# Two expert layers: the gated product in PSUM, a third gate/up bank, and earlier loads and splits of the second layer's experts

**Profiler page.** One profiled execution on the slowest core, in us unless ns is written; L12 is line 12 of the kernel. 1 busy time (PEld: TensorE's weight loads), 2 busy tenths in 40 slices (PEclk: granted clock), 3 DMA queues, 4 the chain that ended last, 5 costly groups with the idle time before them and its releaser, 6 DMA issues. The chain is left out here.

```text
span 575.9 us, 8231 instructions
## 1 busy us (share of the span) xinstructions
PE 420.0 (73%) x2477; PEld 278.9 (48%) x2506; DVE 434.8 (76%) x836; ACT 207.1 (36%) x467; POOL 257.9 (45%) x183
## 2 busy tenths in 40 slices
PE   0847767667768655429992698898988699999880
PEld 0735544444445433415661574345955365666550
DVE  0287689999999996607773935877799998888882
ACT  1522357334523300115652151232344154455440
POOL 0079903544445569171223799936057801111120
PEclk9977796877878887559997689989699599999996
DMA  8985630000000001534111575461373221111003
GB/s 213 295 301 164 251 99 1 1 0 0 2 0 0 2 0 55 216 91 166 57 40 57 149 265 185 160 231 39 102 288 102 72 59 55 32 39 41 24 15 106
DMA packets 26945, 57.18 MB, mean 99 GB/s; under 512 B 4592, under 2 KB 15888, under 8 KB 26640
## 3 DMA queue, kind: packets, MB, share of 16 engines
q1 hardware_dynamic: 16208, 42.07, 22.0%
q10 hardware_dynamic: 8400, 9.89, 6.4%
q0 software_dynamic: 2304, 4.80, 2.6%
HBM read 50.10 MB, written 10.42 MB: 105 GB/s over the span
## 5 line engine op out<-in xcount | busy, mean ns | idle before, releaser
L398 PE MATMUL ps<-big 128*128 (+7 forms) x1333 | 259.5, 334 | 66.3 <-DVE big L1252 17.5
L398 PEld LDWEIGHTS ps<-big 128*128 128x128 bf16 (+3 forms) x1361 | 140.6, 114 | 139.9 <-issue 55.8
L1098 POOL TENSOR_TENSOR big<-big 128x1152 f32<-128x1152 f32 x23 | 60.4, 2625 | 80.6 <-DVE big L1232 78.1
L1043 POOL TENSOR_TENSOR big<-big 128x1536 bf16<-128x1536 f32 (+3 forms) x34 | 74.8, 2200 | 47.0 <-DMA big<-in_ex 40.7
L1079 POOL DMA_INDIRECT by_token<-big,tag_to x28 | 28.1, 1003 | 131.2 <-DVE big L1309 88.2
L1232 DVE TENSOR_TENSOR_SCAN big<-big 128x1152 f32<-128x1152 f32 x24 | 85.5, 3564 | 0.0
L398 PE MATMUL ps<-big,ident 128*128 128x288 f32 x192 | 71.2, 530 | 18.8 <-POOL big L1098 14.0
L937 ACT ACTIVATE big<-ps 128x256 f32<-128x256 f32 x87 | 33.4, 384 | 97.3 <-PE ps L398 76.4
L398 PEld LDWEIGHTS ps<-big,ident 128*128 128x128 f32 x192 | 47.0, 256 | 37.8 <-POOL big L1098 18.3
L871 ACT ACTIVATE big<-big,negA 128x280 f32<-128x280 f32 x96 | 42.8, 517 | 56.0 <-DVE big L1232 56.0
L914 ACT ACTIVATE big<-ps 128x512 bf16<-128x512 bf16 x87 | 51.8, 596 | 4.8 <-PE ps L609 4.8
(11 more groups left out here) (154 smaller groups left out, 442.7 us busy)
## 6 DMA issues: line engine op xcount, KB each, us to landing
big<-in_ex SPq DMA_DIRECT2D x9, 768.0 KB, 4.9
land<-in_ex SPq DMA_DIRECT2D x18, 384.0 KB, 3.1
big<-in_ex SPq DMA_DIRECT2D x9, 576.0 KB, 6.5
big<-in_ex SPq DMA_DIRECT2D x8, 512.0 KB, 8.0
land<-in_ex SPq DMA_DIRECT2D x16, 256.0 KB, 2.7
big<-sorted ACTq DMA_DIRECT2D x31, 129.0 KB, 2.1
big<-in_ex SPq DMA_DIRECT2D x8, 384.0 KB, 8.1
sorted<-in_blank SPq DMA_DIRECT2D x1, 2709.0 KB, 10.4
```

What stands on the lines that cost most here:

```text
L398: return nc.tensor.matmul(o_, l, r, start=start, stop=stop)
L1043: link(PV.tensor_tensor(wpair[L][:, e, lo:hi, 0], wf32[L][:, e, lo:hi], wpair[L][:, e, lo:hi, 1], ALU.subtract))
L1098: PV.tensor_tensor(w, w, Cb[:, q * QUAD:(q + 1) * QUAD, :], ALU.mult).then_inc(sem("prod_done"), 1)
```

**Timings so far.**

| what | value |
|---|---|
| time, median of 3 | 576.81 us |
| the profiled execution's span | 575.9 us |
| VectorE busy | 434.8 us (76%), 836 instructions |
| TensorE matmul busy | 420.0 us (73%) |
| GpSimd busy | 257.9 us (45%) |
| ScalarE busy | 207.1 us (36%) |
| GpSimd subtraction of whole parts, L1043, all forms | x34, 74.8 us, mean 2200 ns |
| bf16 half, L1348, both layers | x87, 33.0 us, mean 379 ns |
| low half, L1350, both layers | x87, 42.5 us, mean 489 ns |
| clamp of up, L1336 | x63, 26.5 us, mean 421 ns |

**Reference program.**

```python
# layer 0: 8 experts, hidden 512, each token goes to its best one
oe  = silu(xe @ w1[e]) * (xe @ w2[e]) @ w3[e]
out = out.astype(bfloat16) * max_prob
# layer 1: 8 experts, hidden 768, each token goes to two; one shared expert sees all
gate = jnp.minimum(xf @ W1, 10.0)
up   = jnp.clip(xf @ W3, -10.0, 10.0)
y    = silu(gate) * up @ W2
```

**Modification.** In both layers the product of Silu(gate) and up is written into the up half of its own PSUM bank, and VectorE reads it from there for the two halves; in layer 1 Silu is also written in place. In layer 1 gate/up goes round three banks (0, 1, 7) instead of two. TensorE waits for the low half of the bank's former chunk before it writes the bank again. In layer 0 reading the tags of a tile and weighing its rows move from VectorE to ScalarE. The whole parts of layer 1's first six experts are all loaded before the landing parts, each expert with a semaphore of its own, and GpSimd splits them one part after each of layer 0's twelve scatters; the rest of the splits begins after the normalization, not after the additions ahead of it. Semaphores of the two layers' routing are merged.

```diff
+        def whole_of(L, e):
+            if L == 0:
+                return f"ld_ex{e % 4}", 32 * (e // 4 + 1)
+            return f"ld_ex{e % 6}", 32 * (1 + e // 6) + (64 if e % 6 < 4 else 0)
+        def gu_bank(L, par, c):
+            return (0, 1, 7)[c] if L == 1 else (LAYERS[L].chunks * par + c) % 2
...
             sp.wait_ge(sem("mo_mm"), NT)
-            load_experts(1, range(early))
+            for e in range(early):
+                load_whole(1, e)
             clear(1)
+            for e in range(early):
+                load_landing(1, e)
...
                 def gate_up(n, par, c, e):
-                    ge(pe, sem(f"silu_done{L}"), q - 1)
-                    ge(pe, sem(f"up_done{L}"), q - 1)
-                    o_ = ps[:, r, 0:2 * CHUNK]
+                    ge(pe, sem(f"h_split{L}"), q - 1 - L)
+                    if L == 1 and isinstance(n, int) and q == 2:
+                        pe.wait_ge(sem("slots"), 2)
+                    o_ = ps[:, gu_bank(L, par, c), 0:2 * CHUNK]
...
+                def read_tags(n, par):
+                    act.wait_ge(sem(f"tx_mm{L}"), n + 1)
+                    ge(act, sem(f"tag_moved{L}"), n - (lay.first + 1))
+                    nc.scalar.activation(tags[:, par, :], t.xt[:, par, ROW:TAGGED].bitcast(F32),
+                                         ACT.Copy).then_inc(sem(f"tag_read{L}"), 1)
+                def weigh(n, par):
+                    act.wait_ge(sem("o_rounded"), n + 1)
+                    nc.scalar.activation(t.ot[:, par, :], rounded[:, par, :], ACT.Copy,
+                                         scale=tag_w[:, par:par + 1]).then_inc(sem("o_done0"), 1)
...
-                        nc.scalar.activation(t.gs[:, r, :], ps[:, r, 0:CHUNK], ACT.Silu).then_inc(sem(f"silu_done{L}"), 1)
+                        nc.scalar.activation(t.gs[:, r, :] if L == 0 else gate, gate,
+                                             ACT.Silu).then_inc(sem(f"silu_done{L}"), 1)
...
             for n in range(L0.tiles):
                 place(0, n, n % 2)
+                if n < 2 * early:
+                    split(1, n // 2, [n % 2])
...
-            pool.wait_ge(sem("h_new"), 3 * NT)
-            for e in range(SPLIT_ATTN):
+            pool.wait_ge(sem("ln_xn"), 3 * NT)
+            for e in range(early):
+                split(1, e, (2, 3))
+            for e in range(early, SPLIT_ATTN):
                 split(1, e)
...
-                            V.scalar_tensor_tensor(t.hf[:, r, :], t.gs[:, r, :], SILU_LIMIT, t.up[:, r, :], ALU.min,
+                            V.scalar_tensor_tensor(up_ps, gate, SILU_LIMIT, t.up[:, r, :], ALU.min,
                                                    ALU.mult).then_inc(sem(f"h_made{L}"), 1)
...
-                            V.tensor_tensor(t.hf[:, r, :], up_ps, t.gs[:, r, :], ALU.mult).then_inc(sem(f"up_done{L}"), 1)
+                            V.tensor_tensor(up_ps, up_ps, t.gs[:, r, :], ALU.mult).then_inc(sem(f"h_made{L}"), 1)
...
-                        V.tensor_copy(t.hb[:, r, 0, :], t.hf[:, r, :]).then_inc(sem(f"h_high{L}"), 1)
+                        V.tensor_copy(t.hb[:, r, 0, :], up_ps).then_inc(sem(f"h_high{L}"), 1)
-                        V.tensor_tensor(t.hb[:, r, 1, :], t.hf[:, r, :], t.hb[:, r, 0, :],
+                        V.tensor_tensor(t.hb[:, r, 1, :], up_ps, t.hb[:, r, 0, :],
                                         ALU.subtract).then_inc(sem(f"h_split{L}"), 1)
```

More of the change, by code:

```diff
@@ L335, in load_whole @@
                 dst = wf32[L][:, e, :]
-                done = sem(f"ld_ex{(L * E + e) % 4}")
+                done = sem(whole_of(L, e)[0])
                 sp.dma_start(dst[:, 0:lay.a], src[:, 0:lay.a]).then_inc(done, 16)
@@ L545, in route @@
                                   k == 0, k == KC - 1)
-                last.then_inc(sem(f"route_mm{L}"), 1)
+                last.then_inc(sem("route_mm"), 1)
             def rank(L):
-                pe.wait_ge(sem(f"chosen{L}"), 1)
+                pe.wait_ge(sem("chosen"), L + 1)
                 c = chosen[:].rearrange("p n e -> p (n e)")
@@ L557, in rank @@
                     last = mm(r[:, NT * E:], tri[:, 1, :], c[:, i * E:(i + 1) * E], i == 0, i == NT - 1)
-                last.then_inc(sem(f"rank_mm{L}"), 1)
+                last.then_inc(sem("rank_mm"), 1)
             def experts(L):
@@ L590, in gate_up @@
                 def gate_up(n, par, c, e):
-                    q, r = CH * n + c, (CH * par + c) % 2
+                    q = CH * n + c
                     if c == 0:
                         ge(pe, sem(f"xT_done{L}"), n + 1)
-                    ge(pe, sem(f"silu_done{L}"), q - 1)
-                    ge(pe, sem(f"up_done{L}"), q - 1)
-                    o_ = ps[:, r, 0:2 * CHUNK]
+                    ge(pe, sem(f"h_split{L}"), q - 1 - L)
+                    if L == 1 and isinstance(n, int) and q == 2:
+                        pe.wait_ge(sem("slots"), 2)
+                    o_ = ps[:, gu_bank(L, par, c), 0:2 * CHUNK]
                     for k, (xk, part) in enumerate(split):
@@ L647, in experts @@
                 if L == 0:
-                    pe.wait_ge(sem("te_ready0"), 1)
+                    pe.wait_ge(sem("te_ready"), 1)
                     for n in range(lay.tiles):
@@ L651, in experts @@
                 else:
-                    pe.wait_ge(sem("rows1"), 1)
+                    pe.wait_ge(sem("rows"), 2)
                     warm(0, 22)
@@ L658, in step @@
                     if isinstance(n, int) and n == lay.first and L == 1:
-                        pe.wait_ge(sem(f"te_ready{L}"), 1)
+                        pe.wait_ge(sem("te_ready"), L + 1)
                     if isinstance(n, int):
@@ L929, in experts @@
                 turned_x(0, 0)
+                if lay.first == 0:
+                    read_tags(0, 0)
                 load_next(0, 0)
@@ L934, in step @@
                         q, r = CH * n + c, (CH * par + c) % 2
+                        gate = ps[:, gu_bank(L, par, c), 0:CHUNK]
                         act.wait_ge(sem(f"gu_mm{L}"), q + 1)
-                        ge(act, sem(f"h_split{L}"), q - 1)
-                        nc.scalar.activation(t.gs[:, r, :], ps[:, r, 0:CHUNK], ACT.Silu).then_inc(sem(f"silu_done{L}"), 1)
+                        if L == 0:
+                            ge(act, sem(f"h_split{L}"), q - 1)
+                        nc.scalar.activation(t.gs[:, r, :] if L == 0 else gate, gate,
+                                             ACT.Silu).then_inc(sem(f"silu_done{L}"), 1)
                         if c == 0 and not (isinstance(n, int) and n == lay.tiles - 1):
                             turned_x(n + 1, 1 - par)
+                            if not isinstance(n, int) or n + 1 >= lay.first:
+                                read_tags(n + 1, 1 - par)
+                        if L == 0 and c == 1 and not (isinstance(n, int) and n < 2):
+                            weigh(n - 2, par)
                         if not isinstance(n, int) or q >= 2:
@@ L950, in experts @@
                 if L == 0:
+                    for n in range(lay.tiles - 2, lay.tiles):
+                        weigh(n, n % 2)
                     for par in range(2):
@@ L1011, in _ @@
             act.wait_ge(sem("cleared1"), 16)
-            act.wait_ge(sem("rows1"), 1)
+            act.wait_ge(sem("rows"), 2)
             in_row = tl[1].row[:, :, 0:ROW].bitcast(F32)
@@ L1036, in split @@
                 nonlocal pieces
-                lay, n = LAYERS[L], L * E + e
+                lay = LAYERS[L]
                 for part in parts:
                     if part < 2:
-                        pool.wait_ge(sem(f"ld_ex{n % 4}"), 32 * (n // 4 + 1))
+                        name, landed = whole_of(L, e)
+                        pool.wait_ge(sem(name), landed)
                         lo, hi = ((0, lay.a), (lay.a + lay.b, lay.cols))[part]
@@ L1061, in sort @@
                 pool.wait_ge(sem(f"cleared{L}"), 16)
-                pool.wait_ge(sem(f"rows{L}"), 1)
-                pool.wait_ge(sem(f"slots{L}"), 1)
+                pool.wait_ge(sem("rows"), L + 1)
+                pool.wait_ge(sem("slots"), L + 1)
                 for k in range(lay.top):
@@ L1284, in rows @@
                 V.tensor_copy(r[:, :, D:half_row], r[:, :, P:D])
-                V.tensor_copy(r[:, :, half_row + D:ROW], r[:, :, half_row + P:half_row + D]).then_inc(sem(f"rows{L}"), 1)
+                V.tensor_copy(r[:, :, half_row + D:ROW], r[:, :, half_row + P:half_row + D]).then_inc(sem("rows"), 1)
             def experts(L, between=None):
@@ L1306, in made @@
                     if shared_tile:
-                        last = V.tensor_copy(o_, out_ps)
+                        V.tensor_copy(o_, out_ps).then_inc(sem(f"o_done{L}"), 1)
                     elif L == 1:
-                        last = V.tensor_scalar(o_, out_ps, tag_w[:, par:par + 1], None, ALU.mult)
+                        V.tensor_scalar(o_, out_ps, tag_w[:, par:par + 1], None, ALU.mult).then_inc(sem(f"o_done{L}"), 1)
```

(33 more changed lines are left out.)

**After the run.** New time over old: 1.038, so slower.

The changed kernel takes 596.7 us (median of four runs, 596.09 to 599.31) against 576.85 us (median of four runs of the kernel before): 1.038 times as long, 95% interval 1.031 to 1.045. It is slower, where faster was forecast.

A forecast was written before the change was run, and what follows sets the result against it. From 418 us VectorE and TensorE alternate as the limit, VectorE setting the pace in the shared tiles. The terms -12.0 + 1.7 - 3 - 7.4 - 2 + 2.2 + 2.5 + 0.5 sum to -17.5, so 559 us, range 547 to 570.

The forecast's parts named there:

- the weighing on ScalarE: Layer 0: weighing a tile's rows on ScalarE instead of VectorE was to add 0.5 us.
- the splits: Layer 0: the split between the last two scatters was to delay the last scatter by about 2.2 us.
- the early loads: First layer's sort and first row loads: six experts' whole parts (8 MB) loading together were to add perhaps 2.5 us.
- cast and low half: Layer 1's shared tiles: with the product in PSUM, GpSimd's splits no longer slow these two VectorE operations, 12.0 us off.
- the slower cast: Layer 1's 15 shared chunks: the cast at 425 instead of 309 ns gives 1.7 us back; the loop's idle absorbs it.
- The normalization: Between the layers: splits wait for six normalizing operations, which fall from 9.26 to 1.9 us, 7.4 us off.
- The third bank: Layer 1: removes TensorE's wait for the clamp L1336; half of VectorE's 6.1 us idle behind it, 3 us, gained.
- Attention: Attention between the layers: lighter GpSimd work there may give 2 us, an estimate.
- the strongest way to be slower: Loads and splits stall layer 0's tiles, PSUM operands slow VectorE, loop loses 0.2 us a chunk: about 585 us; slower 0.07.

**Why the prediction was wrong.**

The main cause of the slowdown is a wait, not work: reading a tile's tags (two numbers a row: weight and destination) was moved to ScalarE, in front of its copy of the turned halves of the product. ScalarE takes its instructions in order, and the tag read may not start before VectorE has used the former tags, at the end of the new chunk. So once a tile the copy comes late and TensorE stands behind it. In ten routed tiles ScalarE waited 16.8 us for the tags and TensorE 11.2 us for the copy. With the tag read alone put back on VectorE the kernel fell from 596.7 to 577.0 us and the routed tiles from 107.6 to 89.0 us; with the tag read alone moved to ScalarE in the old kernel it rose from 575.5 to 601.9 us (one run); with the read left on ScalarE but moved behind the copies it took 568.3 us (one run). The Trainium skill says that ScalarE's queue is strict FIFO (PSUM — Partial Sum Buffer, Engine vs sequencer instructions); the trace agrees: the halves were turned by 526.63 us, and ScalarE, idle for 1.58 us, copied them at 528.78, behind the tag read.

**The step that failed.** The prediction charged 0.5 us for the weighing on ScalarE and, without a reason, nothing for the tag read. It never asked what each moved operation waits for and what stands behind it in ScalarE's queue. The tag read's price was about 20 us. Two further terms were too small, the splits and the early loads: of the 38 us between the 559 us forecast and the 596.7 measured, the tag read makes up about 20, the splits 10 and the loads 6. These are estimates from the runs and stages below; the parts overlap in layer 0, where the tag read alone added 8.8 us to the old kernel's tiles but its return took only 2.1 us off the changed kernel's.

**The splits between layer 0's scatters: mis-sized.** The prediction charged them 2.2 us, one split ahead of the last scatter, and nothing for the others. They cost 12.6 us: with both ScalarE moves undone the kernel took 574.5 us with the splits there and 561.8 without them. The gap ahead of the last scatter grew by 2.7 us (4.06 against 1.34), near what was charged; the ten gaps before it by 1.0 us each. A scatter, its landing, the tags, the rounding, the weighing and the next scatter form one loop that sets layer 0's pace: 3.9 us a tile without splits in these ten gaps, 4.8 with them. In the tile that was followed, VectorE's copy of the tags, which meets GpSimd's reads, took 1.09 instead of 0.17 us, and the scatter started 0.76 instead of 0.27 us after the weighing. The two were not varied one by one. GpSimd's idle time between scatters, 2.7 us and more before the change, was not free.

**The early loads: right in kind, too small.** 2.5 us were allowed for 8 MB of weights sharing the DMA engines with the sort; it was 8.5 (11.8 to 20.3 us from the sort's first scatter to the first turn of a tile's x). In that stretch the DMA engines moved 399 GB/s, busy all the time, where before the change it was 74 GB/s at a busy share of 0.26. Held back until after the sort, the loads gave most of it back there and took it from the next tiles' rows: 578.0 us, against 577.0 without the hold.

**The weighing on ScalarE** was priced at 0.5 us. With the tags on VectorE, putting it back too took layer 0's tiles from 69.5 to 67.4 us; in the whole time the intervals overlap (1.004, 0.999 to 1.009, and 0.997, 0.993 to 1.001, of the kernel before), so its price is small there and not settled. What it costs without the splits was not tried.

**What was right.** The prediction held that VectorE's cast and low half, which read SBUF, are slowed by GpSimd's splits, and that with the product in PSUM they are not. VectorE's groups before the change in the stretch with the last two splits, 438 to 470 us:

```profile
L1350 DVE TENSOR_TENSOR big<-big 128x256 bf16<-128x256 f32 x11 | 10.2, 927 | 0.4
L1348 DVE CAST big<-big 128x256 bf16<-128x256 f32 x11 | 9.9, 899 | 0.4
L1341 DVE SCALAR_TENSOR_TENSOR big<-big 128x256 f32<-128x256 f32 x10 | 6.0, 600 | 0.3
L1336 DVE TENSOR_SCALAR big<-ps 128x256 f32<-128x256 f32 x10 | 4.1, 414 | 0.0
```

And after it, 430 to 476 us, with the same two splits:

```profile
L1382 DVE CAST big<-ps 128x256 bf16<-128x256 f32 x22 | 9.3, 425 | 0.8
L1384 DVE TENSOR_TENSOR big<-ps,big 128x256 bf16<-128x256 f32 x22 | 9.3, 424 | 0.8
```

The prediction took 12.0 us off for the two operations and gave 1.7 back for the slower cast, 10.3 together, and the stage up to the first routed scatter fell by 10.3 us. The mechanism is right, the exact match partly luck: the product itself, L1341, also read SBUF alone and was slowed, 600 ns against 425 in the undisturbed loop, about 1.8 us that the sum left out. That PSUM alone did this was not tried by itself; the third bank and Silu in place came with it. The Trainium skill says that a VectorE instruction with two SBUF inputs contends with a GpSimd instruction that reads SBUF, that one in a two-port mode contends with GpSimd, and that one outside those modes with at most one SBUF input does not (SBUF — State Buffer, Who interferes with whom). This trace agrees: the low half took 927 ns with two SBUF inputs, 424 with one. The Trainium skill also says that fp32 from PSUM gets no faster mode than the single rate (VectorE: DVE Perf Modes, Why PSUM operands drop a tier); the trace agrees: the undisturbed cast went from 309 to 424 ns, as the prediction had taken from the 425 ns of the clamp, which read PSUM already.

The normalization shrank as forecast: its six operations take 1.79 us instead of 9.26, where 1.9 had been expected. Of these 7.5 us only 5.2 reached the stage, as something else now ends last: the normalization is done at 345.17 us, but the turns of its results start only at 346.44, behind 32 matmuls that TensorE runs for warming. The third bank was to give 3 us; the routed tiles gained 1.2 us in all with the tags on VectorE (89.0 us against 90.3), the slower cast included. Before the change TensorE had waited only 3.8 us for the clamp in the routed loop; 5.7 of the 6.1 us of idle time that the prediction halved lie behind ScalarE's Silu. Attention gave 5.3 us where 2 were guessed; 3.0 of them go with TensorE's clock, which the sum did not have (below).

The prediction named, as the strongest way to be slower, that loads and splits stall layer 0 while PSUM operands slow every VectorE operation, to about 585 us. Its first half came true; its second did not: with the tag read back on VectorE and the product still in PSUM a routed tile takes 6.17 us, against 6.23 before.

Put together: without the tag read, the weighing and the splits in layer 0 the rest of the change takes 561.8 us, 0.977 of the kernel before (0.971 to 0.984), close to the 559 that was forecast for the whole. That is partly luck: the loads cost more than the sum allowed and the third bank gave less, while attention gave more. The forecast had the main gains and missed what moved work would hold up.

**What to carry to other kernels.**

Before an operation is moved to an idle engine, list what it waits for and what stands behind it in that engine's queue: a busy share says nothing of either, and a 0.2 us read, done once a tile, cost 20 us by standing in front of a copy that another engine needed. If it must move, put it behind the work that others wait for, or give it another buffer. Ask the same of work put in the gaps of an engine that issues scatters: if scatter, landing and next scatter form a loop, the gap is part of that loop's latency.

**What the runs showed of the hardware.**

A GpSimd scatter that follows an arithmetic operation of GpSimd starts later than one that follows a scatter: 0.76 us after VectorE's weighing against 0.27, with GpSimd idle for 1.41 us ahead of it. The kernel before shows the same at the first scatter of each layer's tiles, which follows a split: 0.78 and 0.81 us after VectorE, though GpSimd had been idle for 10.5 and 13.4 us, and 0.27 to 0.29 us at later ones. Why is not settled.

Attention's first 48 matmuls ran faster after the change, 11.88 instead of 14.92 us, with the same work. The granted clock of TensorE before the change, in a stretch from their start (third number from the end of a line, in shares of 2.4 GHz; then the DMA engines' busy share and GB/s):

```profile
330.50:335.00 4.50, 4.50 (x12) 3.21 (x11) 0.81 (x2) 0.65 (x1) 4.42 (x2) 0.50 0.87 310
```

and after it:

```profile
347.90:352.00 4.10, 4.08 (x17) 3.26 (x18) 1.55 (x3) 1.66 (x3) 3.06 (x4) 1.00 0.52 139
```

Both kernels run the same 32 warming matmuls ahead, 6.5 us long. As they end the clock is at 1.00, 2.4 GHz, in both. Before the change six pairs of transposes with gaps of 0.35 to 1.18 us follow, waiting for slow normalizing operations; the clock is at 0.50, the 1.2 GHz level, from 327 to 336 us, and the matmuls begin at it. After the change the transposes come in one go of 1.16 us, and the matmuls run at 1.00 from the start. The old kernel with the tags on ScalarE, which keeps the slow normalization, took 14.93 us here, and all kernels with the new one 11.88 to 11.91. So 3.0 of the 5.3 us that attention gained go with the closed gaps and the clock. That the gaps lowered the clock was not tried by itself, nor where the rest came from.
